# Adding up the squares of the second FFN's gelu output on GpSimd in place of VectorE

## The diff under test

The seven adds of a tile into `S4` leave VectorE's `max_sum` and stand in GpSimd's program, between the stores of the output blocks. Operands, shapes, types and the semaphore `s_s4` stay; the wait for the use of the last tile's sum (`s_ht`) goes along. The fold of `S4` over its four slots stays on VectorE. The output store of the last block of tile t-2 is issued at the second group of section A of tile t.

```diff
@@ vector_program, max_sum
             if g == 1:
                 if t > 0:
                     v.wait_ge(s_mt, t)
-                    v.wait_ge(s_ht, t)
                 hp = HR[:, hslot(t, 0):hslot(t, 0) + 4, :]
                 cv.inc(v.tensor_tensor(out=MX4[:], in0=hp, in1=hs, op=ALU.max))
                 cv.inc(v.tensor_tensor(out=MN4[:], in0=hp, in1=hs, op=ALU.min))
-                v.wait_ge(s_hsq, NF2 * t + 4 * g + 4)
-                v.tensor_tensor(out=S4[:], in0=HSQ[0][:], in1=HSQ[1][:], op=ALU.add).then_inc(s_s4, 1)
             else:
                 cv.inc(v.tensor_tensor(out=MX4[:], in0=MX4[:], in1=hs, op=ALU.max))
                 cv.inc(v.tensor_tensor(out=MN4[:], in0=MN4[:], in1=hs, op=ALU.min))
-                v.wait_ge(s_hsq, NF2 * t + 4 * g + 4)
-                v.wait_ge(s_s4, 7 * t + g - 1)
-                v.tensor_tensor(out=S4[:], in0=S4[:], in1=HSQ[g % 2][:], op=ALU.add).then_inc(s_s4, 1)
             cv.wait()
@@ gpsimd_program
-        for n in range(NB * NT):
+
+
+        def sum_squares(t, g):
+            if g == 0:
+                return
+            p.wait_ge(s_hsq, NF2 * t + 4 * g + 4)
+            if g == 1:
+                if t > 0:
+                    p.wait_ge(s_ht, t)
+                else:
+
+                    p.wait_ge(s_v, NF1 * NT)
+                p.tensor_tensor(out=S4[:], in0=HSQ[0][:], in1=HSQ[1][:], op=ALU.add).then_inc(s_s4, 1)
+            else:
+                p.wait_ge(s_s4, 7 * t + g - 1)
+                p.tensor_tensor(out=S4[:], in0=S4[:], in1=HSQ[g % 2][:], op=ALU.add).then_inc(s_s4, 1)
+
+        def store_out(n):
             p.wait_ge(s_oe, n + 1)
             p.dma_start(out=outd[n * 128:(n + 1) * 128, :],
                         in_=WB[(NW + n) % 2][:]).then_inc(s_wos[(NW + n) % 2], 16)
+
+        def section_A(t):
+            for g in range(8):
+                if t >= 2 and g == 1:
+                    store_out(NB * (t - 2) + 3)
+                sum_squares(t, g)
+
+        section_A(0)
+        section_A(1)
+        for t in range(NT):
+            for k in range(3):
+                store_out(NB * t + k)
+            if t + 2 < NT:
+                section_A(t + 2)
+            else:
+                store_out(NB * t + 3)
```

## What the kernel has to compute

```python
x = x + L0_attn(_layernorm(x))      # diagonal state space layer, then silu-gated FFN (F = 2736)
x = x + L0_ffn(_layernorm(x))       # the FFN that the change acts on (F = 4096)

def bitlinear(x, w, b):
    xq = act_quant(rmsnorm(x))      # rmsnorm: x * rsqrt(mean(x*x) + 1e-5); act_quant: 127/max|x| per token
    wq = weight_quant(w)            # ternary, one scale
    return jnp.einsum('bsd,fd->bsf', xq, wq) + b

def _L0_ffn_ref(x, w1, b1, w2, b2):
    h = bitlinear(x, w1, b1)        # [T, 4096]
    h = jax.nn.gelu(h, approximate=False)
    return bitlinear(h, w2, b2)     # needs mean(h*h) and max|h| over the 4096 features of each token
```

## The kernel as it stood

| what | value |
|---|---|
| time, median of 3 runs (lowest to highest) | 2453.2 us (2447.6 to 2564.99) |
| the profiled execution's own time / its span | 2471.53 us / 2470.0 us |
| busy share of the span: PE, DVE, ACT, POOL | 83%, 63%, 27%, 5% |
| chain that ended last, by engine | PE 41%, DVE 30%, issue 11%, ACT 8%, DMA 8% |
| PE in 1851 to 1928 us (a section A): busy / of | 61.47 us / 77.00 us, granted clock 0.98 |
| PE's wait for the gelu, `psP L454 <- ACT HR L1032`, 1330 to 2450 us | 101.9 us in 55 waits |
| one add into S4 on DVE (128x2048 float32) | 2.28 us, 56 of them in the kernel |

### Profiler output for the unedited kernel

The page is one execution under the profiler, slowest core; times in us unless marked ns, Lnnn a source line. Parts: engine busy times, 40 slices in busy tenths (PEclk is TensorE's granted clock), DMA queues, the critical chain, the costliest instruction groups (busy, mean ns, idle before and its releaser), DMA issues.

```text
span 2470.0 us, 28034 instructions; the slowest of 8 cores (2436.3 to 2470.0 us)
## 1 busy us (share of the span) xinstructions
PE 2051.8 (83%) x9586; PEld 918.8 (37%) x9586; DVE 1546.9 (63%) x2248; ACT 661.9 (27%) x914; POOL 124.7 (5%) x231
## 2 busy tenths in 40 slices
PE   1469999999897987989788768888887888888789
PEld 0134444434443443434333324333333333334344
DVE  2535665566678687785432588667677766757661
ACT  2021221203121131221304641523425152342500
POOL 2300000000001010010000000000000000000000
PEclk9589998889999999999899989999999999999999
DMA  9941644436354453543135001102020100101011
GB/s 194 173 131 45 194 154 145 145 127 206 104 186 154 149 184 120 194 156 120 35 90 175 1 1 43 60 27 76 4 99 1 70 34 35 68 9 60 1 52 68
DMA packets 78812, 240.14 MB, mean 97 GB/s; under 512 B 9040, under 2 KB 18640, under 8 KB 78672
## 3 DMA queue, kind: packets, MB, share of 16 engines
q1 hardware_dynamic: 52000, 162.12, 20.8%
q0 software_dynamic: 26672, 76.23, 10.6%
HBM read 197.09 MB, written 58.72 MB: 104 GB/s over the span
## 4 chain that ended last, share of the span: by engine, by line
PE 41%; DVE 30%; issue 11%; DMA 8%; ACT 8%; DVEq 1%; SPq 0%; ACTq 0%; POOL 0%; POOLq 0%
PE psP L411 11%; PE psP L471 8%; PE psP L389 7%; PE psP L395 7%; PE psP L454 5%; ACT HR L1032 4%; DVE S L815 4%; DMA w3sb<-w3p 4%; DVE YQ L866 3%; DVE BN L524 3%; DVE MN L812 2%; DVE Q L676 2%; DVE TMP L673 2%; DVE MX L811 1%; PE psT L299 1%
## 5 line engine op out<-in xcount | busy, mean ns | idle before, releaser
L454 PE MATMUL psP<-xqT,f1q 128*128 128x512 f16 x2048 | 466.7, 387 | 102.5 <-ACT HR L1032 102.5
L471 PE MATMUL psP<-f2q,HR 128*128 128x512 fp8e4 x2048 | 470.1, 390 | 9.2 <-DVE HR L869 9.2
L389 PE MATMUL psP<-zT,w1sb 128*128 128x512 bf16 (+1 forms) x1408 | 359.7, 402 | 57.1 <-DVE GV L698 55.4
L411 PE MATMUL psP<-w2sb,GV 128*128 128x512 bf16 (+1 forms) x1408 | 337.0, 395 | 32.6 <-DVE GV L698 31.9
L395 PE MATMUL psP<-zT,w3sb 128*128 128x512 bf16 (+1 forms) x1408 | 346.6, 391 | 0.0
L454 PEld LDWEIGHTS psP<-xqT,f1q 128*128 128x128 fp8e4 x2048 | 199.7, 99 | 368.5 <-issue 149.0
L471 PEld LDWEIGHTS psP<-f2q,HR 128*128 128x128 f16 x2048 | 204.2, 101 | 259.2 <-issue 39.7
L1013 ACT ACTIVATE GV<-psP 128x512 bf16<-128x512 f32 (+1 forms) x176 | 104.8, 596 | 522.4 <-PE psP L389 522.1
L389 PEld LDWEIGHTS psP<-zT,w1sb 128*128 128x128 bf16 (+1 forms) x1408 | 139.3, 102 | 237.0 <-issue 117.3
L698 DVE TENSOR_TENSOR GV<-GV,psP 128x512 bf16<-128x512 bf16 (+1 forms) x176 | 120.2, 683 | 171.0 <-PE psP L395 129.0
L411 PEld LDWEIGHTS psP<-w2sb,GV 128*128 128x128 bf16 (+1 forms) x1408 | 136.6, 101 | 215.3 <-issue 92.0
(11 more groups left out here) (108 smaller groups left out, 1499.5 us busy)
## 6 DMA issues: line engine op xcount, KB each, us to landing
XB<-x SPq DMA_DIRECT2D x64, 512.0 KB, 6.9
WB<-f1p SPq DMA_DIRECT2D x64, 512.0 KB, 4.0
WB<-f2T SPq DMA_DIRECT2D x64, 512.0 KB, 4.0
xbh<-XB POOLq DMA_DIRECT2D x32, 512.0 KB, 3.0
XB<-xbh SPq DMA_DIRECT2D x32, 512.0 KB, 5.0
x1h<-XB POOLq DMA_DIRECT2D x32, 512.0 KB, 4.1
XB<-x1h SPq DMA_DIRECT2D x32, 512.0 KB, 4.9
WB<-x1h SPq DMA_DIRECT2D x32, 512.0 KB, 3.4
```

The source lines that it names most:

```text
L389: mm = e.matmul(psG[fs % 2][0:fsz, :], w1sb[:, o + c * fsz:o + (c + 1) * fsz], zT[:, c, :], start=(c == 0), stop=(c == NC - 1))
L411: mm = e.matmul(pair1[k][hf][:], GV[0:FSZ[fs], fs, k * 128:(k + 1) * 128], w2sb[0:FSZ[fs], fs, hf * 512:(hf + 1) * 512], start=(fs == 0), ...
L454: mm = e.matmul(psH[fc % 2][:], f1q[:, fc, c * 128:(c + 1) * 128], xqT[t % 2][:, c, :], start=(c == 0), stop=(c == NC - 1))
L471: mm = e.matmul(pair2[k % 2][hf][:], HR[:, hslot(t, fc), k * 128:(k + 1) * 128], f2q[:, fc, hf * 512:(hf + 1) * 512], start=(fc == 0), sto ...
```

## A guess before measuring

The prediction took a ring of square, add, square, gelu and PSUM bank to bound section A. It summed +91 us (gaps), +20 (fold) and -14 (tile 1) to +97 us, expecting 2550 us, range 2490 to 2615.

## Timing with the edit

The edit cost 3.2% of the run time.

The changed kernel takes 2523.48 us (median of 4 runs, 2520.62 to 2544.16). Against the kernel before the ratio is 1.0316, 95% interval 1.022 to 1.0413: slower. (The runs of the kernel before scatter, 2447.6 to 2582.85 us, since some fall in a disturbed state of the chip that the ratio leaves out; its undisturbed runs lie near 2450 us.)

What follows compares the result with a forecast made beforehand.

Steps and rivals of the forecast that it cites:

- a ring (square, add, next group's square, gelu, PSUM bank, matmuls): Section A of each tile: this cycle of waits takes 9.02 us a group, while PE works 7.07 us of it.
- under 3.9 us: Section A: the time GpSimd's add must stay below, 1.7 times DVE's, for the cycle of waits to get shorter.
- The estimate of 5.8 us: GpSimd's add into S4: guessed between 2.28 and 6.8 us, at twice to twice and a half DVE's time.
- a share for waiting beside VectorE: GpSimd's add: part of its estimated 5.8 us was to be lost beside DVE's maxima and quantising.
- The way to the other side: Section A: GpSimd adds at nearly DVE's pace, the gap falls to 2.5 us, time near 2390 us; faster had chance 0.02.
- Tile 1: The tile where DVE is full: its six or seven adds moved away come back as about -14 us.
- relieved of an operation is relieved of its time: DVE loses 56 adds, 128 us; it idles in most of section A, so only tile 1 gains, about -14 us.
- The late fold: End of each tile: the last add holds up the fold PE waits for, about 2.5 us each, +20 us.
- The largest term: Section A: the gap between groups' squares grows to 6.0 us, 1.9 us more, 48 times: +91 us.

## Looking back

### Why the direction was right and the terms were not

The main cause of the 72 us (stage 2 took 1148.9 us before and 1220.7 us after): in section A, the first projection of a tile, ScalarE's first square of a group of four chunks waits for the add of the group before, and on GpSimd that add takes 4.32 us. The gap between the last square of a group and the first of the next grows from 4.09 to 4.68 us. That gives 45 us in section A of the seven steady tiles (all but tile 1): 28 us in the gaps themselves, which add up to 200.6 us where they were 172.4 us, and the other 17 us in TensorE's clock. With the kernel before given an extra 0.7 us VectorE operation in that gap, and no GpSimd work, the gaps added up to 200.3 us, the same sections took 507.7 us (changed kernel 507.8, before 462.9) and the kernel took 2502.96 us, ratio 1.0204. The other 27 us come from VectorE operations that are held while GpSimd adds: 14 us in and behind tile 1, and 13 us behind the other tiles, where a held minimum delays a fold.

- The forecast said that a ring (square, add, next group's square, gelu, PSUM bank, matmuls) sets the pace of section A, and not TensorE's or VectorE's load. That was right. With that wait relaxed by one group the kernel before took 2390.41 us, ratio 0.9751, and a group fell from 9.0 to 6.9 us.
- The forecast said that the add has to take under 3.9 us to gain. As a bound it was sound; with the handovers that the trace shows (0.21 us ahead of the add, 0.15 us behind it) it is 3.7 us, and the add takes 4.32 us in the median (4.06 to 5.16). The estimate of 5.8 us was too long: the gap grew by 0.59 us, not 1.9, and 48 of that are 28 us, not 91. The forecast had added a share for waiting beside VectorE; GpSimd's add was hardly delayed, it was VectorE that waited. The Trainium skill's page "GPSIMD Engine Reference", section "Elementwise — side-by-side cycle accounting", states 4497 ns for an add of 2048 float32 elements, and the trace is close to it for this add, whose second input is bf16 (4.32 us).
- The way to the other side, an add at nearly VectorE's pace, was put at 2390 us. Its own gap of 2.5 us, 1.6 us less 48 times, gives about 2376 us. No add was that fast, so nothing hung on it.
- The clock was missing from the sum. Behind a pause of 2.5 us or more the same 32 matmuls took mostly 8.4 to 8.8 us in about every third group, against 7.07 us. On core 2 that is 12 of 36 groups of the steady tiles, where it was 3 in the kernel before, and TensorE's busy time in these sections rose from 400.8 to 420.0 us. The windows below are of the changed kernel, tile 2: the pause, the stretch behind it, and the rest of the group (the window, its us, busy us of PE, PEld, DVE, ACT, POOL, then granted clock, DMA share, GB/s).

```profile
1585.70:1588.20 2.50, 0.00 (x0) 0.00 (x0) 2.40 (x2) 1.30 (x3) 0.96 (x1) 1.00 0.00 0
1588.20:1591.00 2.80, 2.75 (x7) 1.02 (x8) 2.69 (x3) 1.93 (x3) 0.00 (x0) 0.50 0.00 0
1591.00:1597.00 6.00, 5.96 (x26) 2.40 (x24) 4.93 (x4) 2.13 (x3) 3.14 (x1) 0.95 0.00 1
```

  The granted clock is at the lower level, 1.2 of 2.4 GHz, as TensorE comes back from the pause. In the kernel before, with pauses of 1.95 to 2.1 us, such groups are rarer: at most one in a steady tile, on all eight cores.
- Tile 1 was forecast as a gain of 14 us, because VectorE is full there and loses seven adds. It lost 14 us: section A gained 4, but TensorE then waited 19.6 us for the quantiser, against 6.5 us before. The step that failed is "relieved of an operation is relieved of its time". Each add on GpSimd held one VectorE operation for nearly as long as the add took (219 us of surplus busy time on 56 adds, 3.9 us each). With tile 1's adds back on VectorE the stretch behind it fell from 94.2 to 75.9 us.
- The late fold was forecast at 20 us, by the add that ends late. It cost 13 us, and the path was another: the fold waits for the last minimum of the tile, which is held until GpSimd's add ends. With the last add of each tile back on VectorE the stretches behind the other tiles lost 14 us and TensorE's wait went from 5.4 back to 3.7 us; behind tile 1 another 6.6 us went.
- By the stretches the sum should have read 28 (gaps), 17 (clock), 14 (tile 1) and 13 (fold), 72 us, where the forecast had 91, nothing, -14 and 20, 97 us. The largest term was three times too large, and two errors of the opposite sign, 17 us for the clock and 28 us on tile 1, made up for most of it. That 2523 us came so near to 2550 us is luck to that extent.

Left open: the ring and the holding do not simply add. With the wait relaxed in both kernels stage 2 still differs by 58 us, nearly all of it behind the sections; the faster the ring, the more the holding costs. And what decides whether the clock falls behind a pause is not shown.

### What to carry to other kernels

Before moving work off a busy engine, see whether a wait in a ring ends on that work. If one does, time the gap in the ring, not the engine's load, and compare it with the duration on the new engine. Look for a wait that is stricter than its buffers need before moving anything: here one group of slack took 2.5% off the kernel before. And when a VectorE operation that did not change takes several times its old duration, with its end just behind a GpSimd operation's end, it is likely held, and most of its "busy" time is a wait.

### What the runs showed of the hardware

- While GpSimd adds two SBUF tensors, a VectorE operation with two SBUF inputs (the minimum, 1.22 us) and one with a single input (float32 to f16, 1024 elements in 0.69 us) are held; they took 5.08 and 4.37 us and ended 1.08 and 0.55 us after GpSimd, beside 55 of the 56 adds. The Trainium skill's page "SBUF — State Buffer", section "Who interferes with whom", calls the port pair that the two engines share an exclusive lock; the trace agrees, for whole instructions. VectorE's busy time rose by 91 us where 128 us of adds had left it.
- GpSimd's add takes the same time with bf16 inputs (4.38 us in the median) as with a float32 and a bf16 one (4.32 us).
- Pauses of 2.1 to 3.1 us are followed by TensorE's lower clock in some groups and not in others of the same length. Beside the 28 us by which the gaps grew, the slower matmuls behind them were worth another 17 us.
